# A scan and mixture-of-experts kernel: expert chunks of 3, 3, 3, 3, 2, 2 blocks, and own buffers for the results of the last seven blocks

### What does this kernel compute?

```python
def step(buf, q_i):                       # 192 times, one after the other
    ki = jnp.concatenate([buf, jnp.zeros((B, 1, D), feature.dtype)], axis=1)
    scores = jnp.einsum('bwd,d->bw', q_i[:, None, :] * ki, w2_w) + w2_b[0]
    alpha = jax.nn.softmax(scores, axis=1)
    v_i = jnp.einsum('bwd,bw->bd', ki, alpha)
    return jnp.concatenate([buf[:, 1:, :], v_i[:, None, :]], axis=1), v_i
...
y = jnp.tanh(v_local) * feature + feature
x = x + ga * _layer_norm(y, ln_g, ln_b)
h = _layernorm(x, axis=-1) * (1 + cb) + sb
topk_scores, topk_idx = jax.lax.top_k(h @ router_w + router_b, 2)
# for each expert: relu(h @ W1 + b1) @ W2 + b2, weighted by the softmax of the two scores
x = x + gb * ffn
```

### What was edited?

Chunks 4 and 5 now hold two blocks each instead of three and one, 23 tiles each instead of 31 and 15. Sixteen tiles of chunk 4 stand in stage 12, from tick 5. The epilogue of block 15 takes its parts at ticks 5, 8, 9 and 12 on ACT and PE, instead of 10, 16, 17 and 18. The results of blocks 9 to 15 go to h_T, which is no longer read then, instead of to two buffers in turn; they are combined after all else on VectorE, and stored after all tiles. GpSimd issues the fill of chunk 4 a step earlier and the gather of block 9 ahead of the scatter of block 15. The work for a scan step 12, whose results nothing reads, is left out.

```diff
-CHUNKS = ((0, 3), (3, 3), (6, 3), (9, 3), (12, 3), (15, 1))
+CHUNKS = ((0, 3), (3, 3), (6, 3), (9, 3), (12, 2), (14, 2))
...
-    4: ((13, 0, 31),),
-    5: ((13, 31, 15),),
+    4: ((12, 5, 16), (13, 0, 7)),
+    5: ((13, 7, 23),),
 }
-COMBINE = {5: (0, 1), 6: (2,), 8: (3, 4), 9: (5,), 11: (6, 7), 12: (8,), 13: (9, 10, 11, 12, 13, 14)}
-REST = (15,)
+COMBINE = {5: (0, 1), 6: (2,), 8: (3, 4), 9: (5,), 11: (6, 7), 12: (8,)}
+OWN = 9
...
+def epilogue_ticks(s):
+
+    return (5, 8, 9, 12) if s == FINAL else (EPI_NORM, EPI_COLS, EPI_LOGITS, STEP0 + TB)
...
+        def results(blk, k, g):
+
+            if blk < OWN:
+                return yc[:, blk % 2, k, g, :]
+            return h_T[:, 2 * (blk - OWN) + k, D * g:D * (g + 1)]
...
-                    if s <= FINAL:
-                        if comb and t == 10:
-                            store_result(comb[0])
-                    elif t in (18, 26, 34):
-                        store_result(comb[(t - 18) // 8])
-                if s < FINAL:
+                    if comb and t == 10:
+                        store_result(comb[0])
+                if s + 1 < FINAL:
                     store_values(s)
                     rows_stored(s + 1)
...
-            for blk in COMBINE[FINAL + 1][3:] + REST:
+            for blk in range(OWN, NBLK):
                 store_result(blk)
...
-                if blk >= 2:
+                if 2 <= blk < OWN:
                     pool.wait_ge(s_out[b], 16 * G * (blk // 2))
...
             scatter(NBLK - 2, (1,))
-            fill(NCH - 2)
+            gather(OWN)
             scatter(NBLK - 1)
             fill(NCH - 1)
-            for blk in COMBINE[FINAL + 1] + REST:
+            for blk in range(OWN + 1, NBLK):
                 gather(blk)
...
                         if t == STEP0 + TB:
                             values_cols(s)
-                            scores(s + 1)
-                            for half in range(2):
-                                values_rows(s, half)
+                            if more:
+                                scores(s + 1)
+                                for half in range(2):
+                                    values_rows(s, half)
...
-                    if scan and j == TB:
+                    if scan and j == TB and s + 1 < FINAL:
                         window_max(s + 1)
...
-            for blk in REST:
+            for blk in range(OWN, NBLK):
                 for i in range(4 * G):
                     combine(i, blk)
```

More of the change, by code:

```diff
@@ L357, in adaln_block_kernel @@
         s_give = [sem(f"s_give{q}") for q in range(RING)]
-        s_yc = [[sem(f"s_yc{b}_{g}") for g in range(G)] for b in range(2)]
+        s_yc = [[sem(f"s_yc{b}_{g}") for g in range(G)] for b in range(2 + NBLK - OWN)]
         s_cmb = sem("s_cmb")
@@ L421, in store_result @@
                     sp.dma_start(out[GB * g:GB * (g + 1), TB * blk:TB * (blk + 1), :],
-                                 yc[:, blk % 2, 0, g, :]).then_inc(s_out[blk % 2], 16)
+                                 results(blk, 0, g)).then_inc(s_out[blk % 2], 16)
             def rows_stored(blocks):
@@ L486, in _ @@
                     store_result(comb[1])
-            for blk in COMBINE[FINAL + 1][3:] + REST:
+            for blk in range(OWN, NBLK):
                 store_result(blk)
-            sp.wait_ge(s_ring, 16 * G * NSCAN + ROWS0)
+            sp.wait_ge(s_ring, 16 * G * (NSCAN - 1) + ROWS0)
             for b in range(2):
@@ L618, in gather @@
             def gather(blk):
-                b, n_th = blk % 2, CHUNK_OF[blk]
+                b, n_th = blk % 2 if blk < OWN else 2 + blk - OWN, CHUNK_OF[blk]
                 pool.wait_ge(s_yslot, n_th + 1)
@@ L629, in gather @@
                         at = y_slots[:, k, G * blk + g:G * blk + g + 1]
-                        pool.indirect_dma_start(yc[:, b, k, g, :], None, y_dram[0:128 * TILE0[n_th + 1], :],
+                        pool.indirect_dma_start(results(blk, k, g), None, y_dram[0:128 * TILE0[n_th + 1], :],
                                                 bass.IndirectOffsetOnAxis(at, 0)).then_inc(s_yc[b][g], 16)
@@ L780, in body @@
             def body(s, blk, done, scan):
+                e_norm, e_cols, e_logits, e_end = epilogue_ticks(s)
+                more = scan and s + 1 < FINAL
                 for t in range(ticks_of(s) if s is not None else TICKS):
@@ L790, in body @@
                             old_rows(s, (t - OLD) // 8)
-                        if t == NEXT_Q:
+                        if t == NEXT_Q and more:
                             queries_out(s + 1)
                     if blk is not None:
-                        if t == STEP0 + TB:
+                        if t == e_end:
                             top_exp(blk)
@@ L799, in body @@
                             scale_attn(blk, range(2 * (t - STEP0), 2 * (t - STEP0) + 2))
-                        if EPI_NORM <= t < EPI_NORM + G:
-                            normalise(blk, t - EPI_NORM)
-                        if t == EPI_LOGITS:
+                        if e_norm <= t < e_norm + G:
+                            normalise(blk, t - e_norm)
+                        if t == e_logits:
                             h2_cols(blk)
-                    if scan and t == STEP0 + TB:
+                    if more and t == STEP0 + TB:
                         window_exp(s + 1)
@@ L1019, in body @@
                             y_to_rows(blk)
-                        if t == EPI_COLS:
+                        if t == e_cols:
                             h2_to_cols(blk)
-                        if t == EPI_LOGITS:
+                        if t == e_logits:
                             logits(blk)
-                        if t == STEP0 + TB:
+                        if t == e_end:
                             rank(blk)
@@ L1360, in combine @@
             def combine(i, blk):
-                b, g, at = blk % 2, i // 4, i % 4
-                y1, y2 = yc[:, b, 0, g, :], yc[:, b, 1, g, :]
+                b, g, at = blk % 2 if blk < OWN else 2 + blk - OWN, i // 4, i % 4
+                y1, y2 = results(blk, 0, g), results(blk, 1, g)
                 col_of = slice(G * blk + g, G * blk + g + 1)
                 if at == 0:
-                    dve.wait_ge(s_yc[b][g], 32 * (blk // 2) + 32)
+                    dve.wait_ge(s_yc[b][g], 32 * (blk // 2) + 32 if blk < OWN else 32)
                     m = dve.tensor_scalar(y1, y1, g1_all[:, col_of], None, ALU.mult)
@@ L1510, in body @@
                         step_mix(s, j, place)
-                    elif j >= 0 and not scan:
+                    elif j >= 0 and blk is not None and not scan:
                         for p in range(4):
```

### What does the profiler show before the change?

How to read it: one execution, slowest core, us unless ns; L and a number is a source line. 1 busy time by engine, 2 the same in 40 slices (tenths; PEclk the granted TensorE clock), 3 DMA queues, 4 the chain that set the end, 5 groups by cost and what they waited for, 6 DMA issues and landing times.

```text
span 1024.3 us, 26663 instructions
## 1 busy us (share of the span) xinstructions
PE 692.6 (68%) x8094; PEld 614.0 (60%) x8094; DVE 653.4 (64%) x3280; ACT 445.0 (43%) x1541; POOL 411.9 (40%) x575
## 2 busy tenths in 40 slices
PE   2227223269697887878796959788797964998860
PEld 2116122158577676767685858667686953898750
DVE  6492555985858686787968586887677675031033
ACT  0332211326363555545372726355564732565440
POOL 6491144722030514533332533351463236742064
PEclk9556655669888888889696979788898996899995
DMA  9940000134141434434343614243463532766552
GB/s 173 141 122 17 0 21 21 38 80 131 38 134 48 127 94 115 115 100 118 80 119 85 169 42 142 67 132 107 111 175 78 137 94 68 218 191 192 152 148 57
DMA packets 116381, 107.39 MB, mean 105 GB/s; under 512 B 15985, under 2 KB 88625, under 8 KB 116242
## 3 DMA queue, kind: packets, MB, share of 16 engines
q1 hardware_dynamic: 104242, 84.30, 33.0%
q0 software_dynamic: 9920, 20.34, 6.7%
q10 hardware_dynamic: 2080, 1.05, 0.3%
HBM read 75.22 MB, written 27.26 MB: 100 GB/s over the span
## 4 chain that ended last, share of the span: by engine, by line
PE 46%; DVE 24%; POOL 7%; SPq 7%; issue 6%; ACT 6%; DMA 3%; ACTq 0%; POOLq 0%; DVEq 0%
PE ps_h L975 14%; PE ps_y L993 10%; PE ps_wide L928 6%; SPq L399 3%; PE ps_y L994 2%; PE ps_wide L950 2%; PE ps_wide L943 2%; POOL yc L630 2%; DVE prod L1439 2%; PE ps_x L968 2%; PE ps_scan L908 2%; POOL x_sb L581 2%; DVE col L1446 2%; ACT hid L757 2%; PE ps_wide L872 1%
## 5 line engine op out<-in xcount | busy, mean ns | idle before, releaser
L975 PE MATMUL ps_h<-x_T,w_cur 128*128 128x128 f32 x1360 | 206.1, 299 | 10.1 <-issue 5.9
L975 PEld LDWEIGHTS ps_h<-x_T,w_cur 128*128 128x128 f32 x1360 | 180.8, 206 | 37.9 <-issue 27.2
L757 ACT ACTIVATE hid<-ps_h,b_sb 128x128 f32<-128x128 f32 x680 | 195.3, 378 | 7.6 <-issue 7.1
L993 PE MATMUL ps_y<-w_sb,hid 128*128 x1360 | 184.2, 279 | 19.0 <-ACT y_out L765 18.3
L993 PEld LDWEIGHTS ps_y<-w_sb,hid 128*128 128x128 f32 x1360 | 166.7, 193 | 24.3 <-issue 24.1
L630 POOL DMA_INDIRECT yc<-y_dram,y_slots x128 | 123.5, 965 | 135.1 <-DMA out_dram<-yc 56.4
L593 POOL TENSOR_TENSOR rstd<-mv,eps_t 128x4 f32<-128x4 f32 x32 | 6.4, 200 | 380.6 <-DVE mv L1164 301.6
L609 POOL DMA_INDIRECT xs_dram<-h_rows,slots x128 | 129.2, 1009 | 46.0 <-issue 43.3
L744 ACT ACTIVATE wgt<-cross 128x1 f32<-128x1 f32 (+3 forms) x192 | 61.9, 322 | 117.7 <-DVE cross L1451 60.3
L1437 DVE SCALAR_TENSOR_TENSOR prod<-wgt,cross 128x1 f32<-128x1 f32 (+3 forms) x192 | 33.1, 172 | 122.0 <-ACT wgt L744 119.5
L968 PE MATMUL ps_x<-ident,xg 128*128 128x128 f32 x170 | 52.0, 306 | 66.6 <-ACT x_T L750 53.1
(11 more groups left out here) (220 smaller groups left out, 1354.7 us busy)
## 6 DMA issues: line engine op xcount, KB each, us to landing
w_cur<-in_L_ffn_W_dram SPq DMA_DIRECT2D x170, 256.0 KB
xg<-xs_dram SPq DMA_DIRECT2D x170, 64.0 KB
y_dram<-y_out SPq DMA_DIRECT2D x170, 64.0 KB
x_sb<-in_L_attn_feature_dram SPq DMA_DIRECT2D x32, 128.0 KB, 10.7
out_dram<-yc SPq DMA_DIRECT2D x64, 64.0 KB
ring_rows<-v_rows SPq DMA_DIRECT2D x48, 64.0 KB
w_sb<-in_L_ffn_W_dram SPq DMA_DIRECT2D x8, 256.0 KB, 4.5
xs_dram<-h_rows,slots POOLq DMA_INDIRECT x128
```

What stands on the lines that cost most here:

```text
L757: m = act.activation(hid[:, i % 2, f, :], ps_h[:, i % 2, 128 * f:128 * (f + 1)], ACT.Relu, bias=b1_sb[:, e, f:f + 1])
L975: m = pe.matmul(ps_h[:, i % 2, 128 * f:128 * (f + 1)], w1_cur[:, i % WRING, 128 * f:128 * (f + 1)], x_T[:, i % 2, :], start=True, stop=True)
L993: pe.matmul(ps_y[:, 0:128], hid[:, i % 2, f, :], w2_sb[:, e, f, :], start=(f == 0), stop=False)
```

### How long did it take before?

| | |
|---|---|
| time, median of 3 runs | 1029.78 us (1029.31 to 1031.88) |
| the profiled execution, its own time | 1026.25 us |
| its span | 1024.3 us |
| PE busy | 692.6 us (68%) |
| DVE busy | 653.4 us (64%) |
| ACT busy | 445.0 us (43%) |
| POOL busy | 411.9 us (40%) |
| DVE's work on the scores of a 13th scan step | 828.57 to 831.65 us |
| last slots cast, last indirect store of the fill begun | 867.23 us, 887.29 us |

### What did the forecast say?

Bound: last epilogue's chain to rank, PE-bound expert tiles, POOL gathers. Rank 861, 91 us of ticks to 952, 8 us of losses to 960, then 3, 20 and 9: span 992 against 1024.3, so 998 us, range 987 to 1012.

### What happened to the run time?

The kernel now needs 2.5% less time.

The changed kernel takes 1003.41 us (1001.82 to 1008.83), the kernel before 1029.55 us in the same comparison: a ratio of 0.9752, interval 0.9712 to 0.9792, 26 us less. The profiled execution took 1003.0 us with a span of 1001.2 us, 23.1 us under the span before. That this is 3 us less than the 26 us of the medians is scatter: the profiled execution of the kernel before, 1026.25 us, lay under its own median.

What follows compares the result with a forecast made beforehand.

Steps and rivals of the forecast that it cites:

- Rank: The last epilogue's rank product: predicted at 861 us, 3 us earlier than the 863.6 before.
- The dropped window work: In the last scan step: together with a table moved one step back, to bring the rank product 3 us earlier.
- the slower way: Early ticks and epilogue hold each other on ACT and PE; tiles end no sooner than 989.9: 1039 us, slower 0.04.
- 91 us of tiles: On PE, from tick 12 of the last epilogue's stage to the last output: 43 ticks at 2.12 us.
- 8 of losses: Among the last tiles: 8 us added for clock, chunk change and last fill, estimated from some 13 lost before.
- cold clock: One of three causes, with chunk change and last fill, for the 8 us added to the tile ticks.
- The store of the last tile: After the last output: 3 us for this store to land.
- Sixteen gathers: On POOL after the last tile store: gathers of blocks 14 and 15 at 1.25 us each, 20 us.
- The tail behind the gathers: From the gathers of blocks 14 and 15 to the end of the kernel: 9 us.
- 43 ticks from rank: Tile ticks from tick 12 of the last epilogue's stage to the last output, 91 us at 2.12 us each.
- 49 ticks: Tile ticks in the kernel before: should have taken 104 us, took 117, so some 13 us were lost.
- The late fill of the last chunk: Part of the slower case: a late fill of chunk 5 adds 12 us.

### Why was the prediction right, and which of its terms were off?

**The outcome.** The forecast was 998 us, in a range of 987 to 1012, and faster; the kernel took 1003.4 us instead of 1029.6. The main cause is what POOL has left to do at the end. Before, POOL's long wait for tile stores ended at 970.15 us with 32 row gathers of 1.25 us and a wait of 5.7 us for a store of results ahead of it, and its last gather began at 1014.37. After, it ended at 972.13 us with 16 gathers and no wait, and the last began at 991.00. That is 23.4 us, and the spans differ by 23.1. The rest of the tail, from the last gather's begin to the end, is 9.9 us before and 10.2 after.

**Both halves are needed.** With own buffers alone, on the old chunks, the kernel took 1014.8 us: no waits for stores, but the chunk of three blocks lets none of its gathers go before all 31 tiles are stored, so 32 gathers still stand at the end. With the chunks, ticks and order alone, and two result buffers in turn, it took 1017.8 us: the tiles end 12 us earlier, but the gathers wait for result stores that are stuck among tile loads and tile stores. So the gains, 15.4 and 12.3 us, add up to the 26.1 us measured together, within the scatter. The second kernel also leaves out the work for a scan step 12; no run leaves that out alone, so what it is worth by itself is not shown beyond the 2 to 3 us by which the last stage opens earlier.

**The sum, term by term.** The forecast of a span of 992 us had five terms.
- Rank, by which the routing of block 15 is known, was taken at 861 us. It came at 868.7: this is the term that was mis-sized, by 8 us. The dropped window work did help, as forecast, by 3 us: from the first norm statistics of the step before (779.0 before, 780.8 after) to the transposes that open the last stage (835.6 and 834.0) it is 56.6 us before and 53.2 after, and 56.6 with own buffers alone, which keeps that work. What the sum left out, and only the slower way named, is that the epilogue now shares ACT and PE with tiles, in program order: from those transposes to rank it is 28.0 us before and 34.7 after, and 30.3 with all tiles put behind the stage, so 4.4 of the 6.7 us are the tiles' and the rest is not accounted for. One such hold is plain in the trace: DVE had its router difference at 863.45 and waited 3.9 us for an exponential of 0.2 us that stood behind tile work on ACT.
- From rank to the last output 91 us of tiles and 8 of losses were taken, 99; it was 100.8. The losses, 10 us, hold no cold clock, which the forecast had named: the granted clock was 1.00 from 860 to 920 us. They stand mostly at the change of chunks and in the tiles behind it, 7 us from 903.8 to 930.2.
- The store of the last tile, taken as 3 us, took 2.7 (969.5 to 972.13).
- Sixteen gathers, taken as 20 us, took 20.1.
- The tail behind the gathers, taken as 9 us, was 9.0.

**What an early rank is worth.** The forecast counted 43 ticks from rank, because PE takes its work in the order of the ticks and rank stands at tick 12. The count held, but rank is not what has to be early. With the last epilogue put back to its old ticks, rank stands at tick 18 and came at 879.8 us, 11 us later (3 of them from a later scan), and the last output came at 969.1 as before; that kernel took 1000.8 us. Thirteen tiles of the chunk before were begun ahead of rank instead of seven, so 37 ticks were left behind it instead of 43. What holds the last output in both is PE's own row of tiles and, by a few us, the last fill: in the changed kernel the loads of the last chunk waited 3.8 us for it, in the one with the old ticks 4.4. The fill stands on POOL behind the scatter of block 15, and that one behind the gather of block 9 (until 880.9) in the first and behind the slots that follow rank (until 882.0) in the second. That the last outputs agree to 0.1 us is chance, since the scans before them differ by 3 us. An earlier rank at the same tick was not tried, so what the missed 8 us of rank cost the end is not shown.

**The order of gathers and scatters.** The forecast had the fill issued until about 888 us and put nothing down for the gather of block 9 that now stands ahead of it. That gather waited on POOL until 870.8, held the scatter to 880.9 and the fill to 901. With that gather moved behind the fill, the fill was issued by 892 and the last gather came 3.4 us earlier; the kernel took 1001.4 us, 2.1 less, a difference that the times alone don't separate.

**The tiles in the last epilogue's stage.** The forecast let them start the tile work ahead of rank. With all 46 tiles behind that stage the kernel took 1012.0 us, so the early place is worth 8.6 us by the medians; one pair of traces shows 7 us at the last gather, 2.4 of them from a later scan. Seven tiles had their transposes before rank; the other nine of the sixteen came after it.

**A row misread.** The forecast, and the rows it rests on, called the transpose at 872.53 us the first tile of the last stage before; it was the second, the first stood at 869.63. So 49 ticks took 120 us and not 117. The term that rested on it, 8 us of losses, was an estimate and came out at about 10.

**The way to the slower side**, tiles that end no sooner than 989.9 us because epilogue and tiles hold each other, did not come about: they do hold each other, by some 7 us at rank, but the tiles done meanwhile need not be done later, and the last output ended at 969.5. The late fill of the last chunk, priced there at 12 us, did come about and cost 2 to 3.

### What carries over to other kernels?

Count what the last engine in the chain still has in its queue at the moment of its last release, and ask what could have been let go earlier: smaller last chunks and buffers that need no store ahead of them both cut that backlog here, and either alone gave about half. Before you work to make an event early, ask how much of what stands behind it can be done ahead of it; here rank moved by 11 us, six more tiles went ahead of it, and the end did not move. In a queue that serves loads, stores and results in program order, a result store is as late as the loads and tile stores ahead of it (here 46 us behind the combining of its block), so an engine that waits for it is paced by work that it has nothing to do with.

### What did the runs show of the hardware?

- A gather, an indirect DMA, costs POOL 1.25 us from one begin to the next (0.94 us busy, 0.30 between), with few exceptions and in every run: the last 16, with PE idle, took 18.87 us from the first begin to the last in the changed kernel and 18.78 with all tiles put late, and the eight from 901.39 us, with PE at its tiles, took 8.91 to the last begin, 1.27 each. Scatters and fills took 1.27, though single ones took up to 2.62 us busy (at 842.74 us in the kernel before).
- In the stretch from 860 to 880 us the granted clock was 0.56 before, close to the lower of its two levels (1.2 GHz), where PE had stood idle for the inputs of rank and for the fill, and 1.00 after, the upper (2.4 GHz), where it had tiles. Views of both kernels by stretch (PE, PEld, DVE, ACT, POOL busy, clock, DMA share, GB/s), first before, then after:

```profile
860.00:880.00 20.00, 8.82 (x47) 7.90 (x48) 7.44 (x40) 3.89 (x15) 13.35 (x15) 0.56 0.41 127
```

```profile
860.00:880.00 20.00, 18.49 (x163) 18.01 (x162) 10.99 (x51) 11.62 (x48) 7.11 (x8) 1.00 0.58 154
880.00:900.00 20.00, 19.95 (x175) 19.70 (x176) 2.47 (x8) 14.05 (x56) 15.24 (x16) 1.00 0.77 224
900.00:920.00 20.00, 16.21 (x136) 15.11 (x135) 7.24 (x24) 12.40 (x48) 15.31 (x16) 1.00 0.68 181
```

- The same scan, which the change does not touch until its last step, reached one point (the norm statistics of the last but one stage) at 779.0 to 783.2 us in different executions. Differences of 2 to 4 us between two profiles are within that. So the 3.4 us of the moved gather, and the last outputs that agree with old and new ticks, are read only together with the rows that show the waits.
